# Spreading the norms' factors by DMA instead of by TensorE in a fused audio network

**Profiler page.** One profiled execution on the slowest core, in us unless ns is written; L12 is line 12 of the kernel. 1 busy time (PEld: TensorE's weight loads), 2 busy tenths in 40 slices (PEclk: granted clock), 3 DMA queues, 4 the chain that ended last, 5 costly groups with the idle time before them and its releaser, 6 DMA issues.

```text
span 951.3 us, 13321 instructions
## 1 busy us (share of the span) xinstructions
PE 875.7 (92%) x4075; PEld 699.2 (73%) x4075; DVE 490.0 (52%) x1723; ACT 327.8 (34%) x564; POOL 269.6 (28%) x399
## 2 busy tenths in 40 slices
PE   4988999999999999899998999899989999797676
PEld 2767777886878788787787788777878777575554
DVE  6543416343775237732676247732865277336570
ACT  1332334332442343522524333532443243232221
POOL 4133242324231423233232423242233323230100
PEclk9988689987996979987899979997999799668555
DMA  4001021001000010000100010001000010001001
GB/s 153 3 5 45 18 86 50 8 12 40 1 8 2 8 51 8 1 7 0 50 7 1 7 50 7 1 7 34 23 1 7 6 44 0 1 0 51 0 18 39
DMA packets 21129, 20.47 MB, mean 22 GB/s; under 512 B 6432, under 2 KB 19120, under 8 KB 20816
## 3 DMA queue, kind: packets, MB, share of 16 engines
q1 hardware_dynamic: 21072, 19.87, 6.9%
HBM read 16.59 MB, written 3.28 MB: 21 GB/s over the span
## 4 chain that ended last, share of the span: by engine, by line
PE 82%; DVE 6%; issue 4%; POOL 2%; ACT 2%; DMA 1%; SPq 1%; DVEq 0%; POOLq 0%; ACTq 0%
PE pC L339 47%; PE pM L339 18%; PE pT L339 7%; PE pF L339 5%; PE pT L557 4%; DVE s L1141 1%; DMA g<-in_wconv 1%; POOL rstd L1298 1%; DVE top L1129 1%; ACT y L708 1%; DVE swork L1133 1%; PE pT L504 1%; DVE h L1008 1%; DVE y L1021 1%; POOL h L1323 0%
## 5 line engine op out<-in xcount | busy, mean ns | idle before, releaser
L339 PE MATMUL pC<-h,wch 128*128 128x512 f32 x648 | 220.4, 422 | 7.9 <-POOL h L1302 7.9
L339 PEld LDWEIGHTS pC<-h,wch 128*128 128x128 f32 x648 | 125.4, 199 | 36.0 <-POOL h L1323 7.4
L339 PE MATMUL pC<-h,wcl 128*128 128x512 f32 x324 | 133.0, 411 | 0.0
L1298 POOL TENSOR_TENSOR rstd<-vare,cst 128x4 f32<-128x4 f32 x64 | 64.4, 1006 | 195.1 <-DVE vare L1016 195.1
L1008 DVE SCALAR_TENSOR_TENSOR h<-pC,h 128x512 fp32r<-128x512 f32 x128 | 84.5, 688 | 63.7 <-ACT h L708 51.8
L708 ACT ACTIVATE h<-pC 128x512 fp32r<-128x512 f32 x128 | 73.7, 593 | 66.8 <-PE pC L339 63.8
L708 ACT ACTIVATE y<-y,vec 128x512 f32<-128x512 f32 x64 | 50.3, 786 | 133.8 <-DVE y L1021 133.8
L339 PE MATMUL pC<-xh,w0h 89*128 89x512 f32 x128 | 71.3, 557 | 15.6 <-DVE y L1021 7.1
L708 ACT ACTIVATE y<-pC,cen 128x512 f32<-128x512 f32 x49 | 33.5, 683 | 137.7 <-PE pC L339 137.7
L339 PEld LDWEIGHTS pC<-h,wcl 128*128 128x128 f32 x324 | 64.3, 199 | 16.3
L1021 DVE TENSOR_TENSOR y<-y,pC 128x512 f32<-128x512 f32 x49 | 33.6, 685 | 80.7 <-PE pC L339 80.7
(11 more groups left out here) (198 smaller groups left out, 1541.7 us busy)
## 6 DMA issues: line engine op xcount, KB each, us to landing
wr<-sums SPq DMA_DIRECT2D x64, 128.0 KB, 2.0
xt<-in_x SPq DMA_DIRECT2D x18, 160.0 KB, 2.3
wr<-in_wr SPq DMA_DIRECT2D x2, 1024.0 KB, 5.5
sums<-wr SPq DMA_DIRECT2D x2, 1024.0 KB, 4.5
g<-in_wconv SPq DMA_DIRECT2D x1, 1024.0 KB, 9.0
wr<-in_m SPq DMA_DIRECT2D x1, 1024.0 KB, 6.1
out<-res SPq DMA_DIRECT2D x8, 128.0 KB, 2.0
cst<-in_consts SPq DMA_DIRECT2D x1, 417.0 KB, 3.5
```

What stands on the lines that cost most here:

```text
L339: return nc.tensor.matmul(out, lhs, rhs, start=start, stop=stop)
L1298: return G.tensor_tensor(out, in_, cst[:, HALF:HALF + in_.shape[1]], ALU.pow)
```

**Starting point.**

- median of 3 runs: 935.71 us (935.28 to 960.44)
- span of the profiled execution: 951.3 us
- PE busy: 875.7 us (92%), 4075 matmuls
- VectorE, ScalarE, GpSimd busy: 490.0, 327.8, 269.6 us
- chain that ended last: PE 82%, VectorE 6%, issue 4%
- mean granted TensorE clock: 0.857 of full
- PE's waits for GpSimd's roots of norms: 10.2 us in 8 waits

**Reference program.**

```python
def _cnorm(x, g, b):
    m = jnp.mean(x, axis=1, keepdims=True)
    v = jnp.var(x, axis=1, keepdims=True, ddof=1)
    return (x - m) * jax.lax.rsqrt(v + EPS) * g[None, :, None] + b[None, :, None]

h = jax.nn.relu(_cnorm(_conv(x, conv0_w, conv0_b, 5, 3), n0_w, n0_b))
h = jax.nn.relu(_cnorm(_conv(h, conv1_w, conv1_b, 4, 2), n1_w, n1_b))
h = jax.nn.relu(_cnorm(_conv(h, conv2_w, conv2_b, 2, 1), n2_w, n2_b))
h = jax.nn.relu(_cnorm(_conv(h, conv3_w, conv3_b, 2, 1), n3_w, n3_b))
...                       # MLP on h gives imp, and imp the pooling weights wmat
pooled = jnp.einsum('btn,btc->bnc', wmat, f)
return jax.nn.relu(_cnorm(jnp.transpose(pooled, (0, 2, 1)), n4_w, n4_b))
...
h = h + attention(layernorm(h))     # top half of the scores kept
h = h + routed_ffn(layernorm(h))
```

**Change tried.** PE's eight spreads of a group go. SyncE, which so far only loaded and stored, now writes the up to 512 factors of each norm from `rstd` (128 partitions x 4) to a row in DRAM, waits until the write has landed, and reads the row back into a new SBUF tile `rb`, broadcast to 128 partitions. The norm takes its factors from `rb` and no longer from PSUM, so conv0, conv3 and the transposes of `f` wait for `eps` (the last reader of the bank) where they waited for the norm. `rootn` also waits until the previous row has been written. SyncE's list is reordered to hold the spreads.

```diff
+        rb = {n: [sb(f"rb{n}_{r}", [128, WIDE[n]]) for r in range(len(y[n]))] for n in KINDS}
+        ROWS = {1: (0, 1), 2: (2,), 3: (3,), 4: (4,)}
...
+            def wait_alone(semaphore, value):
+
+                sp.wait_ge(semaphore, value)
+                sp.wait_ge(s_const, 32)
+
+            def row_out(n, group, idx):
+                wait_alone(ns[n]["rstd"], at(group, PER[n], idx))
+                dst = a["rows"][ROWS[n][(idx - 1) % len(rb[n])], 0:WIDE[n]].rearrange("(b p) -> p b", p=128)
+                sp.dma_start(dst, rstd[n][:, 0:WIDE[n] // 128], allow_slow_non_contiguous=True).then_inc(ns[n]["row"], 16)
+
+            def row_in(n, group, idx):
+                nb = len(rb[n])
+                r = (idx - 1) % nb
+                landed, free = at(group, 16 * PER[n], 16 * idx), at(group, PER[n], idx - nb)
+                if group[0] is not None:
+                    landed, free = sp.to_reg(landed), sp.to_reg(free)
+                sp.wait_ge(s_const, 32)
+                sp.wait_ge(ns[n]["row"], landed)
+                if not (group[0] is None and group[1] * PER[n] + idx <= nb):
+                    sp.wait_ge(ns[n]["z"], free)
+                row = ROWS[n][r]
+                src = a["rows"][row:row + 1, 0:WIDE[n]].to_broadcast([128, WIDE[n]])
+                sp.dma_start(rb[n][r][:, :], src).then_inc(s_rb[n][r], 16)
+
+            def spread(n, group, idx):
+                row_out(n, group, idx)
+                row_in(n, group, idx)
...
             def body(gf, gb, gc, gd):
-                if gf:
-                    load_x(nxt(gf), 0)
-                    load_x(nxt(gf), 1)
-                if gd:
-                    store(gd)
-                if gc:
-                    load_experts(gc)
+                if gf: load_x(nxt(gf), 0)
+                if gb: spread(2, gb, 2)
+                if gc: spread(4, gc, 1)
+                if gf: spread(1, gf, 1)
+                if gf: spread(1, gf, 2)
+                if gb: spread(3, gb, 1)
+                if gf: load_x(nxt(gf), 1)
+                if gd: store(gd)
+                if gc: load_experts(gc)
+                if gf: spread(2, gf, 1)
+                if gf: spread(1, gf, 3)
+                if gf: spread(1, gf, 4)
...
-            def spread(n, group, idx, bank, blocks=4):
-                pe.wait_ge(ns[n]["rstd"], at(group, PER[n], idx))
-                for b in range(blocks):
-                    m = mm(bank[:, 128 * b:128 * b + 128], rstd[n][:, b:b + 1].to_broadcast([128, 128]), ident)
-                m.then_inc(ns[n]["rb"], 1)
...
-            def norm(n, group, idx, bank, buf=0, cols=512):
-                ve.wait_ge(ns[n]["rb"], at(group, PER[n], idx))
-                V.tensor_tensor(y[n][buf][:, 0:cols], y[n][buf][:, 0:cols], bank[:, 0:cols], ALU.mult)\
+            def norm(n, group, idx, buf=0, cols=512):
+                nb = len(rb[n])
+                ve.wait_ge(s_rb[n][buf], at(group, 16 * PER[n] // nb, 16 * ((idx + nb - 1) // nb)))
+                ve.wait_ge(ns[n]["y"], at(group, PER[n], idx))
+                V.tensor_tensor(y[n][buf][:, 0:cols], y[n][buf][:, 0:cols], rb[n][buf][:, 0:cols], ALU.mult)\
                     .then_inc(ns[n]["z"], 1)
...
             def rootn(n, group, idx, blocks=4):
                 po.wait_ge(ns[n]["eps"], at(group, PER[n], idx))
+                if not (group[0] is None and group[1] * PER[n] + idx == 1):
+                    po.wait_ge(ns[n]["row"], at(group, 16 * PER[n], 16 * (idx - 1)))
```

More of the change, by code:

```diff
@@ L54 @@
 NEG = -3.0e38
+NROWS = 5
 IDENT, TRI, SHIFT, MEANS, ONES = 0, 128, 256, 384, 512
@@ L216, in build @@
         s_pad1, s_pad2 = sem("h1_pads"), sem("h2_pads")
-        ns = {n: {x: sem(f"n{n}_{x}") for x in ("y", "sq", "var", "eps", "rstd", "rb", "z", "act", "hi", "lo")}
+        ns = {n: {x: sem(f"n{n}_{x}") for x in ("y", "sq", "var", "eps", "rstd", "row", "z", "act", "hi", "lo")}
               for n in KINDS}
+        s_rb = {n: [sem(f"n{n}_rstd_on_rows{r}") for r in range(len(y[n]))] for n in KINDS}
         PER = {1: 4, 2: 2, 3: 1, 4: 1}
@@ L294, in _, with middle_last, tail_last @@
             sp.dma_start(m2raw[:, :, :], a["m2"]).then_inc(s_mlpw, 16)
-            def body(gf, gb, gc, gd):
-                if gf:
-                    load_x(nxt(gf), 0)
-                    load_x(nxt(gf), 1)
-                if gd:
-                    store(gd)
-                if gc:
-                    load_experts(gc)
+            def middle_last(gb, gc, gd):
+                spread(2, gb, 2)
+                spread(4, gc, 1)
+                spread(3, gb, 1)
+                store(gd)
+                load_experts(gc)
+            def tail_last(gc, gd):
+                spread(4, gc, 1)
+                store(gd)
+                load_experts(gc)
+            def body(gf, gb, gc, gd):
+                if gf: load_x(nxt(gf), 0)
[10 more added lines that the diff above has]
+                if gf: spread(1, gf, 4)
             body(PRE, None, None, None)
@@ L328, in _ @@
                 body((i, 3), (i, 2), (i, 1), (i, 0))
-            body(None, (None, NG - 1), (None, NG - 2), (None, NG - 3))
-            body(None, None, (None, NG - 1), (None, NG - 2))
+            middle_last((None, NG - 1), (None, NG - 2), (None, NG - 3))
+            tail_last((None, NG - 1), (None, NG - 2))
             body(None, None, None, (None, NG - 1))
@@ L388, in conv0 @@
                         n, value = before[j]
-                        pe.wait_ge(ns[n]["z"], value)
+                        pe.wait_ge(ns[n]["eps"], value)
                     split3(pC[j % 3][:, :], w0h[:, j, :], w0l[:, j, :], xh[:, :], xl[:, :]).then_inc(s_c0, 1)
@@ L437, in conv3 @@
                 if gc:
-                    pe.wait_ge(ns[4]["z"], at(gc, 1, 1))
+                    pe.wait_ge(ns[4]["eps"], at(gc, 1, 1))
                 for t in range(4):
@@ L575, in middle_last @@
                 cumsum(gc)
-                spread(2, gb, 2, pC[2])
                 shares(gc)
@@ L583, in middle_last @@
                 var(3, gb, 1, bank=late3)
-                spread(4, gc, 1, pM[0], 2)
-                spread(3, gb, 1, late3)
                 ffn_layer(gd, 0)
@@ L640, in body @@
                 if gf: spread0(gf, 1)
-                if gb: spread(2, gb, 2, pC[2])
                 if gc: var(4, gc, 1, blocks=2)
@@ L646, in body @@
                 if gf: conv1(gf, 0, 1, range(4, 8))
-                if gc: spread(4, gc, 1, pM[0], 2)
-                if gf: spread(1, gf, 1, pC[0])
                 if gd: ffn_layer(gd, 0)
@@ L652, in body @@
                 if gd: ffn_layer(gd, 1)
-                if gf: spread(1, gf, 2, pC[1])
                 if gb: var(3, gb, 1)
@@ L661, in body @@
                 if gf: conv0(gf, 1, (3,), None)
-                if gb: spread(3, gb, 1, pM[0])
                 if gf: conv0(gf, 1, (4, 5), None)
@@ L677, in body @@
                 if gf: conv1(gf, 1, 1, range(0, 4))
-                if gf: spread(2, gf, 1, pC[2])
                 if gf: var(1, gf, 3, 0)
@@ L682, in body @@
                 if gb: mlp2(gb, (2,))
-                if gf: spread(1, gf, 3, pC[0])
                 if gf: var(1, gf, 4, 1)
                 if gb: mlp2(gb, (3,))
-                if gf: spread(1, gf, 4, pC[1])
             pe.wait_ge(s_dset, 5)
@@ L1169, in middle_last @@
                 overs(gc)
-                norm(2, gb, 2, pC[2])
+                norm(2, gb, 2)
                 copy_shares(gc)
@@ L1176, in middle_last @@
                 eps(3, gb, 1, bank=late3)
-                norm(4, gc, 1, pM[0], cols=GB * TN)
-                norm(3, gb, 1, late3)
+                norm(4, gc, 1, cols=GB * TN)
+                norm(3, gb, 1)
                 ln1_stats(gc)
@@ L1231, in body @@
                 if gf: scale_x(gf, 1)
-                if gb: norm(2, gb, 2, pC[2])
+                if gb: norm(2, gb, 2)
                 if gc: eps(4, gc, 1, blocks=2)
                 if gf: eps(1, gf, 1, 0)
-                if gc: norm(4, gc, 1, pM[0], cols=GB * TN)
-                if gf: norm(1, gf, 1, pC[0], 0)
+                if gc: norm(4, gc, 1, cols=GB * TN)
+                if gf: norm(1, gf, 1, 0)
                 if gc: ln1_stats(gc)
@@ L1239, in body @@
                 if gf: eps(1, gf, 2, 1)
-                if gf: norm(1, gf, 2, pC[1], 1)
+                if gf: norm(1, gf, 2, 1)
                 if gb: eps(3, gb, 1)
@@ L1245, in body @@
                 if gf: quad_x(ng, 0)
-                if gb: norm(3, gb, 1, pM[0])
+                if gb: norm(3, gb, 1)
                 if gf: low0(gf, 1, (3, 4, 5))
@@ L1260, in body @@
                 if gc: topk(gc, range(4, 5))
-                if gf: norm(2, gf, 1, pC[2])
+                if gf: norm(2, gf, 1)
                 if gb: sum_g2(gb, (1,))
@@ L1264, in body @@
                 if gc: topk(gc, range(5, 7))
-                if gf: norm(1, gf, 3, pC[0], 0)
+                if gf: norm(1, gf, 3, 0)
                 if gf: eps(1, gf, 4, 1)
@@ L1269, in body @@
```

(5 more changed lines are left out.)

**Effect.** The edit cost 66.3% of the run time.

The kernel after takes 1557.96 us (median of 3 runs, 1553.73 to 1563.74) against 935.71 us: a ratio of 1.663 (95% interval 1.655 to 1.671), 622 us more, or 9.7 us for each of the 64 norms.

What follows compares the result with a forecast made beforehand. It took PE, busy 92% of the span, to set the time in steady groups. Steady groups changed by about 0 and exposed trips added 15 us: 935.7 + 15, about 950 us, range 905 to 990.

Steps and rivals of the forecast that it cites:

- the likeliest single outcome, slower: Whole kernel: slower by over 2%, chance 0.46; within 2% had 0.27.
- The faster outcome that it allowed: Trips of 5 us or less fit the slack, a steady group keeps 5 of 8.8 us: 911 us; faster had chance 0.27.
- The size of the trip: From root to factors: write 3.5 to 4.5 us, broadcast read 2.5 us, together 6 to 7 us.
- Which norms are waited for: Only some trips exposed: three or four in the first group and the last two, 4 to 6 us each.
- a steady group change by about 0: Steady groups: second half's 3.1 us becomes waiting plus 2 to 4 us; first half keeps some 3 of 5.7 us.
- the first and the last groups paying 15 us together: First group and last two, with little other work filling PE: exposed trips add 15 us in all.
- the blocking by program order for two places: Waiting norms hold next group's conv0 low halves (chain adds 2 to 4 us) and those of conv0's last four phases.
- PE's saved time: Spreads leave PE: 5.7 us in a group's first half, 3.1 us in its second, 60 to 75 us over eight groups.
- Longer idle time lowers the clock: On PE: longer idle time may keep its clock low for longer; no size given.

**Why the prediction was wrong.**

The prediction was 950 us, range 905 to 990; the kernel took 1558 us. The direction of the likeliest single outcome, slower, was right; the size was not. The faster outcome that it allowed, 911 us with trips of 5 us or less, does not hold either: with a trip of 3.3 us the kernel took 965.0 us.

**The main cause.** Every norm waits for its factors, and the way that brings them (the trip) became 12.7 us long: 8.1 us for the write to DRAM and 4.6 us for the broadcast read back. The eight trips of a group of signals stand one behind the other: they fill 100 of the 177.0 us of a steady group, which took 102.5 us before. With both transfers and TensorE's spreads left out, the kernel took 915.4 us; so the transfers, as waited for, cost 643 us. The larger part is that the write goes out as 512 pieces of 4 bytes: with 128 pieces of 16 bytes, the same 2 KB, it landed in 1.5 us and the kernel took 1121.0 us, 437 us less.

**The size of the trip was the first step that failed.** The prediction put the write at 3.5 to 4.5 us and the read at 2.5, from transfers of 128 and 160 KB that took 2.0 and 2.3 us. Those go in pieces of 1 KB and more, and say nothing of 4-byte pieces. The count of pieces is in the profiles: packets under 512 bytes rose from 6432 to 39200, by 32768, which is 56 x 512 + 8 x 256 for the writes and 16 for each of the 128 new transfers. In the Trainium skill, "DMA: Bandwidth & Descriptors", "Rules for kernel authors", a strided last dimension "Lowers to one descriptor per element"; the trace agrees, with 512 packets for 2 KB. From a trip of 5.4 us (16-byte pieces, 1121.0 us) to 12.7 us (1558.0 us) the time rises by 60 us for each us. By this rise the 6.2 us between the 6.5 assumed and the 12.7 measured are about 370 us, an estimate, of the 608 us that the prediction missed.

**Which norms are waited for was the second.** The prediction let a steady group change by about 0, with the first and the last groups paying 15 us together, since PE has other matmuls between a norm and its use. On the same line a trip of 6.5 us would give 1121 + 60 x 1.1 = 1187 us, so about 237 us of the miss lie here, an estimate. With a trip of 5.4 us, shorter than the 6 to 7 that the prediction reckoned with, a steady group already took 122.4 us in place of 102.5. The slack between PE's matmuls is not the slack of a norm: VectorE's list has the variance scaling of the next norm, and the low halves that conv0 waits for, behind the multiply of this one. Where two roots are ready together, SyncE's list does the same: it sent the second write 8.0 us after the first. So all eight trips of a group run in series, and a steady group is some 78 us and its trips: 100 us of trips in the change, 44 us with 16-byte pieces. The prediction named the blocking by program order for two places and then counted it there only. With the write left out and a read of 3.3 us kept, the steady groups stayed at 102.5 us; at 5.4 us the trips no longer fit.

**PE's saved time bought almost nothing.** The prediction took 60 to 75 us off TensorE (PE). With neither the spreads nor the transfers the gain was 23 us (915.4 for 938.5), and the steady groups took 102.3 us, as before. The clock gave back most of it: the granted clock of such a group fell from 0.93 to 0.87, which by clock times length is some 6 of the 8.8 us that the spreads had held, an estimate. The fall came as a stretch of some 17 us at 1.2 GHz, right behind idle gaps of 0.75 and 1.65 us. In the Trainium skill, "TensorE: Matmul & The Clock Gate", "Why this matters for your kernels", a long enough idle gap between bursts of matmuls takes the clock back to half rate. These rows agree in that the fall followed idle time, but the kernel before, with gaps of 1.44 and 1.13 us in the same part of its body, stayed at full clock, so what decided between them stays open.

**Longer idle time lowers the clock: right in kind.** The mean granted clock fell from 0.857 to 0.667, and PE was busy for 965 us, 125 us more than without trips (840 us) with the same 3595 matmuls. No run isolated how much of that lies on the path. It can't be much in the steady groups: apart from their trips they took 77 us at a granted clock of 0.67 and 79 us, with 16-byte pieces, at 0.78.

**Traffic.** The same transfers beside the old spread, awaited by no other engine, cost 6.1% (994.7 us), part of it because SyncE's own waits held back the load of the experts. With 16-byte pieces and then four short transfers waited for in turn, a trip of 9.1 us with a third of the small pieces, the kernel took 1360.4 us. With the write alone, a trip of 8.7 us with all of the small pieces, it took 1341.9 us. So the length of the wait decides, and hardly what it is made of.

**What to carry to other kernels.**

Before moving a small step from a busy engine to DMA, price the trip from its producer to its consumer with a transfer of the same piece size, and look at the contiguous pieces and not at the bytes: here 512 pieces of 4 bytes took 8.1 us and 128 of 16 bytes 1.5 us. Then ask of each waiting instruction what stands behind it in its engine's list, the issuing engine's list included; if the producer of the next trip does, the trips add up, here all eight of a group, however idle the DMA queues are. And read a long `issue` piece of the chain against the timeline: here 24 us of it were two trips. And a saving on TensorE counts only after the clock has been looked at: some 60 matmuls fewer in a group left its length at 102.3 us.

**What the runs showed of the hardware.**

- A transfer of one piece of 64 bytes from SBUF to DRAM, waited for before the next is issued, took 1.1 us (4.4 us for four, from the landing of the write before to the issue of the read).
- The broadcast read of one 2 KB row to 128 partitions took 4.6 us directly behind the write of 512 pieces, 3.9 us behind 128 pieces, 3.2 us behind the one-piece transfers and 3.3 us with no write at all. So a read close behind a write was slower although the write had landed; why stays open. At half the bytes (norm 4, 128 KB) the read took 4.6 us too, and 2.9 us with no writes at all; in the change the next norm's write is issued 0.5 us behind it.
- With the small pieces in flight beside the full work of the other engines, the packets that bring instructions took longer. In the kernel with trips that nobody waits for, the instruction queue's 42 packets took 0.4% of the DMA engines' time, the 41 of before 0.1%, and steady groups took 107 to 118 us:

```profile
q14 instruction: 42, 0.34, 0.4%
```

VectorE's idle time that nothing in the profile explains grew beside it (its low halves of h0: 19.1 us for 11.9). That the one causes the other is not shown: in the kernel after, with the same small pieces, the queue's 39 packets took 0.1%.
